# Gated attention and mixture of experts on one core: a shorter inverse root, shared statistics and a new order in the attention part

**Profiler page.** How to read it: one execution, slowest core, us unless ns; L and a number is a source line. 1 busy time by engine, 2 the same in 40 slices (tenths; PEclk the granted TensorE clock), 3 DMA queues, 4 the chain that set the end, 5 groups by cost and what they waited for, 6 DMA issues and landing times.

```text
span 221.0 us, 4145 instructions
## 1 busy us (share of the span) xinstructions
PE 204.7 (93%) x1156; PEld 127.4 (58%) x1156; DVE 158.1 (72%) x471; ACT 129.7 (59%) x216; POOL 66.6 (30%) x69
## 2 busy tenths in 40 slices
PE   7998579999999989999999999999999999999960
PEld 2564233364798634557776676556656766665640
DVE  2679899997589899699338778878786764444440
ACT  2237929637896084629197888788875344344420
POOL 6000000000000000056102366737086858535432
PEclk9999699999999999999999999999999999999998
DMA  6999900000221620249825888979748586554233
GB/s 175 309 429 423 373 7 0 0 1 3 95 96 28 259 95 0 46 191 217 264 93 154 262 164 247 183 156 266 100 80 119 92 129 89 90 98 49 24 33 43
DMA packets 21896, 30.32 MB, mean 137 GB/s; under 512 B 13778, under 2 KB 17234, under 8 KB 20466
## 3 DMA queue, kind: packets, MB, share of 16 engines
q1 hardware_dynamic: 17312, 23.75, 34.3%
q0 software_dynamic: 4416, 6.03, 19.6%
q10 hardware_dynamic: 146, 0.27, 0.5%
HBM read 21.39 MB, written 5.64 MB: 122 GB/s over the span
## 4 chain that ended last, share of the span: by engine, by line
PE 69%; DVE 23%; ACT 2%; issue 2%; POOLq 1%; DVEq 0%
PE bank L1180 26%; PE bank L1198 8%; PE bank L1251 7%; PE bank L1201 4%; PE bank L1188 4%; PE bank L1235 4%; PE bank L1237 4%; PE bank L1236 4%; PE bank L1069 3%; DVE wsl L591 2%; DVE w1l L492 2%; DVE early L651 2%; PE bank L1138 2%; DVE mid L548 1%; DVE w2l L497 1%
## 5 line engine op out<-in xcount | busy, mean ns | idle before, releaser
L401 POOL DMA_INDIRECT mid<-h_rows,rows x23 | 25.7, 1116 | 111.1 <-DVE rows L766 91.2
L1180 PE MATMUL bank<-w1h,mid 128*128 x184 | 59.0, 379 | 0.0
L426 POOL DMA_INDIRECT out_rows<-early,rows x23 | 37.2, 1617 | 38.4 <-DMA out_rows<-early,rows 29.4
L1180 PE MATMUL bank<-w1l,mid 128*128 x92 | 34.9, 379 | 0.0
L815 DVE SCALAR_TENSOR_TENSOR xT_sb<-bank,act_e,sg 128x512 f32<-128x512 f32 x23 | 17.3, 750 | 20.7 <-PE bank L1180 20.7
L1251 PE MATMUL bank<-wd_sb,early 128*128 128x256 f32 x128 | 29.0, 382 | 0.4 <-DVE early L651 0.4
L1180 PEld LDWEIGHTS bank<-w1h,mid 128*128 128x128 f16 x184 | 18.4, 100 | 18.5
L1251 PEld LDWEIGHTS bank<-wd_sb,early 128*128 128x128 f32 x128 | 24.0, 190 | 4.6 <-DVE early L651 1.3
L997 ACT ACTIVATE sg<-bank,silu_e 128x512 f32<-128x512 f32 x23 | 15.8, 687 | 18.0 <-PE bank L1180 18.0
L1235 PE MATMUL bank<-hTh,wsh 128*128 128x512 f16 x64 | 24.3, 379 | 1.9 <-DVE x_sb L833 0.8
L1237 PE MATMUL bank<-hTh,wsl 128*128 128x512 f16 x64 | 24.2, 379 | 0.0
(11 more groups left out here) (212 smaller groups left out, 323.3 us busy)
## 6 DMA issues: line engine op xcount, KB each, us to landing
stage<-in_w SPq DMA_DIRECT2D x8, 1024.0 KB, 5.2
stage<-in_w SPq DMA_DIRECT2D x8, 512.0 KB, 5.6
xT_sb<-in_xT SPq DMA_DIRECT2D x2, 512.0 KB, 6.9
x_sb<-in_x SPq DMA_DIRECT2D x2, 512.0 KB, 8.2
w1l<-in_wg SPq DMA_DIRECT2D x1, 1024.0 KB, 10.8
w1l<-in_wu SPq DMA_DIRECT2D x1, 1024.0 KB, 12.6
wd_sb<-in_wd SPq DMA_DIRECT2D x1, 1024.0 KB, 19.4
h_rows<-w2l SPq DMA_DIRECT2D x2, 512.0 KB, 2.6
```

Of the source, the lines that this page charges most:

```text
L401: pool.indirect_dma_start(out=xg[b % NX], out_offset=None, in_=h_dram, in_offset=bass.IndirectOffsetOnAxis(ap=rows[:, b:b + 1], axis=0)).t ...
L426: pool.indirect_dma_start(out=out, out_offset=bass.IndirectOffsetOnAxis(ap=rows[:, b:b + 1], axis=0), in_=ysb[b % 3], in_offset=None, comp ...
L1180: last = pe.matmul(bank[(0, 2)[side]][:, :], x_[s][:, k * P:(k + 1) * P], w_[:, bass.ds(e, 1), k, side * F:(side + 1) * F].rearrange("p a ...
```

**Timings so far.**

| | before |
|---|---|
| time, median of 3 runs | 223.77 us (222.91 to 226.28) |
| profiled execution, its own time | 222.81 us |
| span of its profile | 221.0 us |
| TensorE matmul (PE) busy | 204.7 us, 93% |
| VectorE (DVE) busy | 158.1 us, 72% |
| ScalarE (ACT) busy | 129.7 us, 59% |
| mean granted clock of TensorE | 0.987 |
| chain that ended last: PE / DVE | 69% / 23% |

**Task.**

```python
x = x + tanh(g_xattn[0]) * xattn(layernorm(x), ctx_512, ...)
x = x + tanh(g_ffn[0]) * ffn(layernorm(x), ...)

def xattn(p, k_v, W_k, b_k, ln_gamma, ln_beta):
    kv = k_v @ W_k.T + b_k
    out = einsum('bij,bjd->bid', p, kv)
    sim = einsum('bid,bjd->bij', out, kv) * 256 ** -0.5
    sim = (sim - mean(sim)) * rsqrt(var(sim) + 1e-6) * ln_gamma + ln_beta
    return softmax(sim)

def ffn(x, ...):   # 8 experts, top 2, inner width 512; shared branch of width 1024
    scores, experts = top 2 of x @ router_w, softmax over the two
    combined = sum over the two of score * (silu(g) * u) @ w2[e],  g, u = split(x @ w1[e])
    shared = (silu(x @ w_gate) * (x @ w_up)) @ w_down
    return combined + shared
```

**Change tried.** The inverse root loses its shift and one of three Newton steps and ends in a cubic step: 8 dependent instructions for 11. ScalarE squares the similarities of two tiles of half one, VectorE takes the statistics of the other two. TensorE makes the keys ahead of the values, and the first half's similarities ahead of the second half's values; the rows are copied out batch by batch. The statistics of half two's rows come after half one's softmax. ScalarE's sums of squares of the shared weights come later. Half one's ups use four bank pairs. The first up takes the high parts first, and warm-up matmuls are 8, 10 and 5 for 13, 10, 12 and 8. Half two's rows are normed on ScalarE. The slot arithmetic (`slots`) comes after a sum and not before it.

```diff
-    MAGIC = float(0x5F3759DF)
+    MAGIC = float(0x5F1FFFF9)
+    ROOT_A, ROOT_B = 2.38924456, 0.7044272181454303
+    CUBE = 0.375 * ROOT_B
+    CUBE_ROOT = CUBE ** 0.5
...
-        G_BANK, U_BANK, Y_BANK = (0, 1, 3), (2, 7, 4), (7, 4, 3)
+        G_BANK, U_BANK, Y_BANK = (0, 1, 3, 5), (2, 7, 4, 6), (7, 4, 3)
...
-            return c % 3 if hf or c < 3 else (c + 1) % 2
+            return c % 3 if hf else c if c < 4 else (c + 1) % 2
...
-                link(dve.tensor_scalar(y.bitcast(i32), v.bitcast(i32), 1, None, ALU.logical_shift_right), between)
-                link(dve.tensor_scalar(y.bitcast(i32), y.bitcast(i32), -1.0, MAGIC, ALU.mult, ALU.add), between)
-                for n in range(3):
-                    link(dve.tensor_tensor(p, y, y, ALU.mult), between)
...
-                        link(dve.scalar_tensor_tensor(q, p, -0.5, v, ALU.mult, ALU.mult), between)
-                        link(dve.scalar_tensor_tensor(to if n == 2 else y, q, 1.5, y, ALU.add, ALU.mult), between)
+                link(dve.tensor_scalar(y.bitcast(i32), v.bitcast(i32), -0.5, MAGIC, ALU.mult, ALU.add), between)
+                link(dve.tensor_tensor(p, y, y, ALU.mult), between)
...
+                    link(dve.scalar_tensor_tensor(q, p, -1.0, v, ALU.mult, ALU.mult), between)
+                    link(dve.scalar_tensor_tensor(y, q, ROOT_A, y, ALU.add, ALU.mult), between)
+                link(dve.tensor_tensor(p, y, y, ALU.mult), between)
+                link(dve.scalar_tensor_tensor(q, p, CUBE_ROOT * ROOT_B ** 2, v, ALU.mult, ALU.mult), between)
+                link(dve.scalar_tensor_tensor(q, q, -10.0 / 3.0 * CUBE_ROOT, q, ALU.add, ALU.mult), between)
+                link(dve.scalar_tensor_tensor(to, q, 5.0 * CUBE, y, ALU.add, ALU.mult), between)
...
-            for t in range(HT):
+            for t in range(2, HT):
                 mark(sim_stats(t))
             settle()
-            for t in range(HT):
+            for t in range(2, HT):
                 last = dve.bn_aggr(mvs[:, t, :], stats[:, t, :])
             link(last)
-            link(dve.tensor_tensor(var[:, 0:HT], mvs[:, 0:HT, 1], cvar[:, 0:HT], ALU.add))
+            mark(dve.tensor_tensor(var[:, 2:HT], mvs[:, 2:HT, 1], cvar[:, 2:HT], ALU.add))
+            dve.wait_ge(ssim_ready, 2)
+            link(dve.scalar_tensor_tensor(var[:, 0:2], ssim[:, 0:2], 1.0 / TB, cvar[:, 0:2], ALU.mult, ALU.add))
+            rsqrt(rs[:, 0:HT], var[:, 0:HT], 0, HT, negative=True)
+            softmax_in(0, HT)
             dve.wait_ge(x_in[1], 16)
-            between = [x_stats(t) for t in range(HT, NT)]
-            rsqrt(rs[:, 0:HT], var[:, 0:HT], 0, HT, between, negative=True)
-            softmax_in(0, HT)
+            for t in range(HT, NT):
+                x_stats(t)()
+            settle()
             x_variance(HT, NT)
-            shared_exponent(0)()
-            settle()
-            shared_scale(0)()
...
-            rsqrt(rh[:, :], var[:, :], 0, NT)
+            rsqrt(rh[:, :], var[:, :], 0, NT, [idle, idle, idle, shared_exponent(0), idle, shared_scale(0)])
             norm_offset(0, HT)
-            link(dve.tensor_scalar(rs[:, HT:NT], rh[:, HT:NT], -1.0, None, ALU.mult))
...
-            normed(0)
+            normed(range(0, 2))
+            shared_exponent(1)()
+            mark(dve.tensor_scalar(rs[:, HT:NT], rh[:, HT:NT], -1.0, None, ALU.mult))
+            normed(range(2, 3))
+            settle()
+            shared_scale(1)()
+            normed(range(3, 4))
             shared_low(0)
...
-                11: [starts, slots],
+                11: [starts],
...
-                0: [second_stats],
-                2: [second_factor],
-                3: [lambda: normed(1)],
-                4: [lambda: shared_low(3)],
+                1: [second_stats],
+                2: [lambda: shared_low(3)],
+                4: [second_factor],
...
-                11: [lambda: scale_of(1)],
+                11: [slots, lambda: scale_of(1)],
...
+            mean_key(0)
             values(0)
             keys(0)
             rows_out(0)
+            rows_out(1)
+            sim_squares(0, 2)
             values(1)
+            mean_key(1)
             keys(1)
-            rows_out(1)
             se.wait_ge(gate_in, 16)
             se.activation(tanhs[:, :], gates, ACT.Tanh).then_inc(tanh_ready, 1)
-            shared_square(0)
+            rows_out_last()
...
             exponentials(0, HT)
-            shared_square(1)
-            for t in range(HT, NT):
-                if t % 2 == 0:
-                    se.wait_ge(sim_done, t // 2 + 1)
-                se.activation(z_sb[:, t, :], sim_of(t), ACT.Square, accum_out=ssim[:, t:t + 1]).then_inc(ssim_ready, 1)
+            sim_squares(HT, NT)
+            for m in range(2):
+                shared_square(m)
             for m in range(2):
                 shared_high(m, 0)
+
+            def normed_here():
+                se.wait_ge(x1_ready, NT)
+                se.wait_ge(sact_ready, 3)
+                se.wait_ge(rh_ready, 2)
+                for t in range(HT, NT):
+                    se.activation(h_sb[:, t, :], x_sb[:, t, :], ACT.Identity, scale=rh[:, t:t + 1], bias=offh[:, t:t + 1]).then_inc(h_too_ready, 1)
...
             hT_high(0)
-            hT_copy(0)
             for m in range(2):
                 shared_high(m, 1)
+            hT_copy(0)
             exponentials(HT, NT)
...
-                5: [lambda: square2(0)],
+                5: [lambda: square2(0), normed_here],
...
-            warm_up(13, 7)
+            warm_up(8, 7)
...
-            values(0)
             pe.wait_ge(bk_in, 16)
             pe.wait_ge(ones_row, 1)
             keys(0)
+            mean_key(0)
+            values(0)
             for b in range(2):
                 ctx_rows(b)
-            values(1)
             for t in range(HT):
                 similarity(t)
+            values(1)
             keys(1)
+            mean_key(1)
...
+            warm_up(10, 7)
             norm_shared(0)
-            warm_up(10, 7)
+            warm_up(5, 7)
             pe.wait_ge(scales_ready, 1)
             norm_shared(1)
-            pe.wait_ge(exp_ready, HT)
-            warm_up(12, 7)
             trans_h(0)
-            warm_up(8, 7)
+
+            def first_up():
+
+                gate, up = bank[G_BANK[0]][:, :], bank[U_BANK[0]][:, :]
+                for m, b in ((0, gate), (1, up)):
+                    for k in range(KC):
+                        pe.wait_ge(hTh_ready, k + 1)
+                        pe.wait_ge(highs_ready, m + 1)
+                        pe.matmul(b, wsh[:, m, k, 0:P], hTh[:, k, 0:512], start=(k == 0), stop=False)
+                    pe.wait_ge(lows_ready, m + 1)
+                    for k in range(KC):
+                        pe.matmul(b, wsl[:, m, k, 0:P], hTh[:, k, 0:512], start=False, stop=False)
+                for k in range(KC):
+                    pe.wait_ge(hTl_ready, k + 1)
+                    for m, b in ((0, gate), (1, up)):
+                        last = pe.matmul(b, wsh[:, m, k, 0:P], hTl[:, k, 0:512], start=False, stop=(k == KC - 1))
+                last.then_inc(sup_done, 1)
```

More of the change, by code:

```diff
@@ L242, in gated_attention_moe @@
         xt_in = [sem(f"xt_in{i}") for i in range(3)]
-        h_high_ready, h_low_ready = sem("h_high_ready"), sem("h_low_ready")
+        h_high_ready, h_low_ready, h_too_ready = sem("h_high_ready"), sem("h_low_ready"), sem("h_too_ready")
         gate_done, up_done, silu_ready, act_ready = (
@@ L251, in gated_attention_moe @@
         SIM_BANK = (0, 1, 3, 6)
-        G_BANK, U_BANK, Y_BANK = (0, 1, 3), (2, 7, 4), (7, 4, 3)
+        G_BANK, U_BANK, Y_BANK = (0, 1, 3, 5), (2, 7, 4, 6), (7, 4, 3)
         def turn(hf, c):
-            return c % 3 if hf or c < 3 else (c + 1) % 2
+            return c % 3 if hf else c if c < 4 else (c + 1) % 2
         def gate_out(hf, c):
-            return sg_first if not hf and c == 2 else sgs[turn(hf, c)]
+            return sg_first if not hf and c == 2 else sgs[min(turn(hf, c), 2)]
         def used(hf, c):
-            if c < 3:
-                return None
-            return max(n for n in range(c) if turn(hf, n) == turn(hf, c)) + hf * SC + 1
+            taken = [n for n in range(c) if turn(hf, n) == turn(hf, c)]
+            return max(taken) + hf * SC + 1 if taken else None
         def sim_of(t):
@@ L453, in rsqrt @@
                 y, p, q = r_y[:, a:b], r_p[:, a:b], r_q[:, a:b]
-                link(dve.tensor_scalar(y.bitcast(i32), v.bitcast(i32), 1, None, ALU.logical_shift_right), between)
-                link(dve.tensor_scalar(y.bitcast(i32), y.bitcast(i32), -1.0, MAGIC, ALU.mult, ALU.add), between)
-                for n in range(3):
-                    link(dve.tensor_tensor(p, y, y, ALU.mult), between)
[L458 to L461, removed]
-                        link(dve.scalar_tensor_tensor(q, p, -0.5, v, ALU.mult, ALU.mult), between)
```

(103 more changed lines are left out.)

**Outcome.** The kernel now needs 1.1% less time.

Timed against the kernel before on the same chip, 20 runs of each, the changed kernel takes 221.75 us (median; 218.29 to 226.79) and the kernel before 222.94 us (222.33 to 226.28). The ratio is 0.9888 with a 95% interval of 0.9863 to 0.9914: 1.1% faster by the ratio, within 2%, or 2.5 us of 222.94. The profiled execution took 221.43 us, its span is 219.6 us for 221.0, and the mean granted clock of TensorE is 0.960 for 0.987. It shows 1.4 us of the gain: it is about 1 us slower than the ratio gives (0.9888 x 222.94 = 220.44). The ratio leaves out every run over 1.5% above the fastest of its kernel, here 11 of the changed kernel's 20; by the medians of all runs the gain is 0.5%, or 1.2 us.

A forecast was written before the change was run, and what follows sets the result against it. One VectorE chain up to the first up, then nearly gapless TensorE, was taken to set the end. Gains of 6.0 us less 2.0 of half clock, plus about 1.1, took 5.1 off 223.77: 218.6 us, between 216.3 and 221.4.

The forecast's parts named there:

- Fewer warm-ups cost 2.0 us, at the first up: Nothing warms TensorE directly before the first up now, so 2.0 us of half clock is charged against the gains.
- Keys first and batch-wise copies bring the similarities 1.2 us forward: First half's similarities, on the chain before the shared branch: they come about 1.2 us earlier, an estimate.
- ScalarE takes two of four statistics: 1.0 us: First half's similarity statistics: ScalarE takes half of 1.56 us off VectorE, with an aggregation, for 1.0 us.
- Two shorter roots and the steps taken off the chain: 2.1 us: VectorE's chain: two inverse roots of 8 steps for 11 give 1.2 us; shared-scale steps, wait and negated factor about 0.9.
- 4.3 − 1.2 = 3.1: 4.3 us is the forecast gain at the normed rows; 1.2 of it is the similarities coming forward.
- Eight matmuls of the first up ahead of the low parts: 1.7 us: First up on TensorE: eight of twelve matmuls, about 0.22 us each, go ahead of the low parts, 1.7 us more.
- The fourth bank pair and the later slot arithmetic: about 1.1 us: TensorE's waits of 0.29 and 0.77 us should go, together about 1.1 us.
- What brings the first up's end forward reaches the end: TensorE runs almost gapless from the first up, so gains there reach the kernel's end, provided VectorE follows.
- gross sum of 6.0 us: Gains ahead before the clock charge: 4.3 us at the normed rows plus 1.7 us in the first up.
- The way to a slower kernel, half clock through four ups: TensorE stays at half clock through the first four ups: about 10 us, leaving 228 us; slower by over 2% had 0.06.

**Why the prediction was half right.**

The forecast was 218.6 us, which is 5.1 us or 2.3% less than the kernel before, with faster by over 2% as the likeliest outcome. The direction was right and the size was not: measured are 1.1% by the ratio 0.9888, and 0.5% by the medians of all runs. The stated range of 216.3 to 221.4 us holds the 220.4 us that the ratio gives, and the median of all runs, 221.75, lies just above it.

**The main cause of the small gain is TensorE's clock ahead of the second up.** The changed kernel reaches its second up at 36.66 us, the kernel before at 36.79. With warm-up matmuls added to the changed kernel at three places (13 for 8 at the start, 4 ahead of the context rows, 13 for 5 and 4 more around the transposes) it reaches it at 32.95 us and takes 218.50 us, 0.9797 of the kernel before (0.9735 to 0.9858). So in the profiled execution (221.43 us) 3.71 us of the 3.84 us that the change wins there are lost again. Half clock, the lower of TensorE's two levels (1.2 for 2.4 GHz), eats 2.98 of them. The other 0.73 us are a context that landed later in that execution: the matmul of the mean key, which waits for the centred context, begins at 7.52 us, and at 6.79 with the warm-ups added (VectorE's centring, which waits for the context, begins between 4.63 and 5.95 us in eight profiles; 5.95 is this one). In the timed runs the added warm-ups are worth 0.9% by the two ratios, about 2.0 us, and 1.5% or 3.25 us by the medians of all runs. The mean granted clock of the profiled execution, 0.960, is below that of most of the 20 (median 0.972), so it may have lost more to the clock than the usual one, but only this one's trace was read. "With the clock held" below means the kernel with the three additions. From the traces, in us:

| kernel | similarities begin | second up begins | between | second up to first expert block |
|---|---|---|---|---|
| before | 11.89 | 36.79 | 24.90 | 71.95 |
| before, first warm-ups 8 for 13 | 13.19 | 38.11 | 24.92 | 71.96 |
| changed | 13.88 | 36.66 | 22.78 | 70.74 |
| changed, first warm-ups 13 for 8 | 12.52 | 35.08 | 22.56 | 70.76 |
| changed, only later warm-ups lengthened | 13.61 | 35.69 | 22.08 | 70.75 |
| changed, both | 12.83 | 34.91 | 22.08 | 70.74 |
| changed, both and 4 ahead of the context rows | 10.87 | 32.95 | 22.08 | 70.75 |

Each column isolates a piece: the first the start (the clock, and when the context landed), the third the clock at the transposes and the first up, the last what comes after. The first block's gate matmul begins at 108.74 before and at 107.40 after.

Point by point, as the prediction put it:

- *Fewer warm-ups cost 2.0 us, at the first up.* The mechanism was right; the place and the size were wrong, and this step failed. At the transposes and the first up half clock costs 22.78 − 22.08 = 0.70 us. At the start, where the forecast saw no cost, the similarities come 13.88 − 10.87 = 3.01 us later, 0.73 of it by the later context and 2.28 by half clock: the eight warm-ups end at 4.54, TensorE waits for the context until 5.97, and the context rows take 3.68 us for 1.92. Cutting only these first warm-ups in the kernel before made the same rows 3.53 us, and keys ahead of values in the kernel before, with its 13 warm-ups, left them at 1.94 us. But the cut is not the whole of it: with the 13 put back in the changed kernel they still took 3.52 and 3.61 us in two profiles. In all half clock cost 2.98 us for 2.0.

- *Keys first and batch-wise copies bring the similarities 1.2 us forward.* At full clock 11.89 − 10.87 = 1.02, about as said; as the change was made they come 1.99 us later. Keys first has little part in the 1.02: the context rows begin at 9.00 for 9.09, four dead matmuls ahead of them included. From there to the similarities it is 1.87 us for 2.80, as the rows are copied batch by batch and the second half's values no longer stand between.

- *ScalarE takes two of four statistics: 1.0 us.* It gave nothing. From the first similarity to the start of the inverse root it is 3.38 us before (11.89 to 15.27) and 3.45 us with the clock held (10.87 to 14.32). VectorE now reads the two tiles that are finished last, so its statistics start when the second pair is there (12.98), instead of right behind the first pair.

- *Two shorter roots and the steps taken off the chain: 2.1 us.* From the first similarity to the first normed row it is 18.27 us before and 16.23 us with the clock held, 2.04 less. The forecast had 4.3 − 1.2 = 3.1 for this stretch; the 1.0 that is missing is that of the statistics. The first root shows both a gain and its price: 3.51 us before, with four row statistics between its steps, and 1.59 after; those four statistics then take 1.40 us behind the softmax.

- *Eight matmuls of the first up ahead of the low parts: 1.7 us.* From the first normed row to the second up it is 6.63 us before and 5.85 with the clock held: 0.78. ScalarE comes to the transposed rows only after the second high part of the shared weights. In the trace of the kernel with the clock held, these two stand in a row on ScalarE:

```profile
28.39 1.15 ACT L926 ACTIVATE wsh<-w1l,wscale_s 128x1024 f16<-128x1024 f32 x1 [0.68 <-DVE wscale_s L512]
29.45 1.06 ACT L998 ACTIVATE hTh<-bank 128x512 f16<-128x512 f32 x2
```

- *The fourth bank pair and the later slot arithmetic: about 1.1 us.* Right: from the second up to the first expert block it is 71.95 before and 70.74 to 70.76 in all five forms of the changed kernel, 1.2 us. This is nearly the whole gain of the profiled execution: 0.13 us at the second up and 1.21 behind it make the 1.34 us at the first block.

- *What brings the first up's end forward reaches the end.* Right as far as the first block, in every row of the table. In the 23 blocks the profiles differ by some tenths: from the first gate matmul to the last sum of block outputs 105.40 us before, 105.16 after, 105.36 with the clock held.

So the gross sum of 6.0 us ahead of the second up was 3.84 (1.02 + 2.04 + 0.78), and the charge of 2.0 was 2.98, with 0.73 of a late context on top. Of the 3.87 us by which the profiled execution falls short there (0.13 for 4.0), 2.16 are gains put too high, 0.98 the charge put too low and 0.73 the context. The way to a slower kernel, half clock through four ups, did not come about: the last four matmuls of the first up already run at full pace (1.03 us).

The Trainium skill, page TensorE: Matmul & The Clock Gate, section Part 1: The HAM clock gate, says that the throttled clock is the default and that activity lifts it, and that the number of slow matmuls at a start differs from run to run. The traces agree: 13 warm-ups at the start took 5.73, 5.22, 5.23, 4.67 and 4.31 us in five profiles.

The spread may come from the same: the changed kernel ranges from 218.29 to 226.79 us in 20 runs, and with TensorE kept busy four runs lie between 218.03 and 218.99. It is not shown: the slowest of the 20 has the highest mean granted clock of them, 0.991. What decides in a single run whether full clock holds at the start was not settled: the same wait of 0.47 us ahead of the context rows was followed by half clock with 13 warm-ups in the changed kernel (twice) and by full clock in the kernel before with keys first. Nor was it settled whether the four dead matmuls in that wait hold the clock by themselves. Of the four executions with them one has a trace, and in it the 13 warm-ups had taken 4.67 us. Where half clock followed the wait they had taken 5.22 and 5.23 us, and where full clock held over the empty wait 4.31.

**What to carry to other kernels.**

Warm-up matmuls are part of the critical path's timing, even though nothing reads them: when a change moves waits of TensorE about, read the durations of the matmuls behind each wait before and after, and try dead matmuls in the waits that stand ahead of critical work: here, at three places together, they took the changed kernel from 0.9888 to 0.9797 of the kernel before. When work is split between two engines, look which part is finished last: here VectorE, on which the next steps wait, was given it, and the split won nothing. The split the other way round was not tried. And price a chain by milestones (first similarity, first normed row, second up, first block) in both traces: the gains and losses that cancel in the total then stand apart.

**What was not expected.**

The granted clock of a profile can read 1.00 while TensorE runs at half pace. In the changed kernel with only its later warm-ups lengthened, every slice of the clock line is 9, and the context rows take 3.59 us for 1.92:

```profile
PEclk9999999999999999999999999999999999999995
```
```profile
1.28 3.60 PE L1099 MATMUL bank<-warm 128*128 128x512 bf16 x8 [1.28 <-DVE warm L516]
...
10.09 3.59 PE L1128 MATMUL bank<-xT_sb,kvc_sb 128*64 128x256 f32 x8 [0.47 <-ACT kvc_sb L946]
```

The eight warm-ups in 3.60 us tell the same: in the changed kernel ten of them took 2.33 us at 22.36 us, at full pace. The Trainium skill, page TensorE: Matmul & The Clock Gate, section Seeing it yourself, warns that recorded clock events have been seen to be unreliable. The trace agrees in its first stretch, and the lengths of known matmuls are what to trust there.
